# Six attention and FFN layers on 8 cores: tiles worked in pairs, PSUM banks by tile parity, array rows alternated

## The diff under test

The layer stage now runs 12 iterations over pairs of tiles, a = 2n and b = 2n+1. The eight banks have no fixed owner: which bank a product of a tile goes to depends on the tile's parity. Most buffers between engines (scaled Q and K, transposed Q, probabilities, transposed probabilities, values in windows, attention) exist twice, by parity. The output product, the FFN's transposes, its normalisation scale, its up and down products, Gelu and the residual adds work on 256 tokens at once. The copies of transposed probabilities are all ScalarE's; before, VectorE had half of them. Q is weighed after K's projection in another order, the factor 8 of the scores is folded into the norms of Q, and ScalarE switches tables once per pair each way. The products of scores and of the mix alternate between the even head (rows 0 to 63) and the odd head (rows 64 to 127) at each product. The weights of a layer are loaded in two parts at other steps. The first two stages are as before.

```diff
+TWO = 2 * P
-        qk_ps = [mem.bank(f"qk{j}") for j in range(2)]
-        ring = [mem.bank(f"ring{j}") for j in range(4)]
-        ffn_x, ffn_gate = mem.bank("ffn_x"), mem.bank("ffn_gate")
+        ps = [mem.bank(f"b{k}") for k in range(8)]
+        PROJ = {Q: ((2, 3), (0, 1)), K: ((0, 1), (4, 5))}
+        TURN = {Q: ((2, 3), (4, 5)), K: ((0, 1), (4, 5))}
+        VALUE, SCORE, MIX = ((6, 7), (6, 7)), ((0, 1), (4, 5)), ((2, 3), (6, 7))
+        PROBS, ATT = ((6, 7), (6, 7)), ((2, 3), (6, 7))
+        OUT, NORM, UPS, DOWNS = ps[6], ps[4], (ps[7], ps[5], ps[2]), ps[3]
...
         def _(pe):
+            def project(m, w, j):
+                if m >= TILES:
+                    pe.wait_ge(x0_out, m // 2 - 1)
+                if w == K and m >= 2:
+                    pe.wait_ge(shifted[j], m - 1)
+                elif w == Q and m % 2:
+                    pe.wait_ge(squared[K][j], m)
...
                 for q in range(PAIRS):
                     for g in range(TILES):
-                        mm = pe.matmul(ring[h][WIN * g:WIN * g + WIN, q * 64:q * 64 + 64],
...
+                        for h in range(2):
+                            mm = pe.matmul(to[h][WIN * g:WIN * g + WIN, q * 64:q * 64 + 64],
+                                           tokens(qT, h)[:, m % 2, q, WIN * g:WIN * g + WIN],
+                                           tokens(kT, h)[:, q, first + WIN * g:first + WIN * g + 2 * WIN],
+                                           start=False, stop=True, skip_group_check=True)
...
+            def mix(m, j):
...
+                for q in range(4 * j, 4 * j + 4):
+                    for g in range(TILES):
+                        for h in range(2):
+                            mm = pe.matmul(to[h][WIN * g:WIN * g + WIN, q * DH:q * DH + DH],
+                                           tokens(pT, h)[:, m % 2, q, WIN * g:WIN * g + WIN],
+                                           tokens(val, h)[:, m % 2, g, q * DH:q * DH + DH],
                                            start=True, stop=True, skip_group_check=True)
...
+                for q in range(4 * j, 4 * j + 4):
+                    mm = pe.matmul(OUT[:, LOW], w_o[:, l % 2, q, :], aT[:, q, :], start=(q == 0), stop=(q == PAIRS - 1),
+                                   skip_group_check=True)
...
-            for n in range(-2, STEPS + 1):
-                score(n, 0)
-                score(n, 1)
...
+            for n in range(-1, STEPS // 2 + 1):
+                a, b = 2 * n, 2 * n + 1
+                score(a)
+                ffn_turn_back(n - 1)
+                project_v(b, 0)
+                ffn_up(n - 1, 0)
+                ffn_up(n - 1, 1)
+                ffn_down(n - 1, 0)
+                ffn_up(n - 1, 2)
+                ffn_down(n - 1, 1)
+                project_v(b, 1)
+                ffn_down(n - 1, 2)
+                turn(b, K, 0)
+                turn(b, K, 1)
+                project(a + 2, K, 0)
+                project(a + 2, K, 1)
+                project(a + 2, Q, 0)
+                turn_probs(a, 0)
+                project(a + 2, Q, 1)
+                turn(b, Q, 0)
+                turn(b, Q, 1)
+                project_v(a + 2, 0)
+                score(b)
+                mix(a, 0)
+                turn_probs(a, 1)
+                project(b + 2, Q, 0)
+                project(b + 2, Q, 1)
+                mix(a, 1)
+                turn_probs(b, 0)
+                turn_probs(b, 1)
+                project(b + 2, K, 0)
+                mix(b, 0)
+                mix(b, 1)
+                project(b + 2, K, 1)
+                turn_att(a, 0)
+                turn_att(b, 0)
+                turn_att(a, 1)
+                turn_att(b, 1)
+                project_out(n, 0)
+                turn(a + 2, Q, 0)
+                project_out(n, 1)
+                turn(a + 2, Q, 1)
+                turn(a + 2, K, 0)
+                ffn_turn(n)
+                turn(a + 2, K, 1)
+                project_v(a + 2, 1)
...
         def _(eng):
+                if there(n - 1) and there(n):
+                    switch_to(ACT.Exp, 2 * (n - 1) + 1)
...
+                if there(n):
+                    switch_to(ACT.Gelu, 2 * n)
...
         def _(dve):
+            for n in range(-1, STEPS // 2 + 1):
+                a, b = 2 * n, 2 * n + 1
+                ffn_normalise(n - 1)
+                maxima(a, 0)
+                norm_sums(b, Q)
+                gated_product(n - 1, 0)
+                maxima(a, 1)
+                gated_product(n - 1, 1)
+                shift(a, 0)
+                gated_product(n - 1, 2)
+                shift(a, 1)
+                add_ffn(n - 1)
+                sums(a, 0)
+                sums(a, 1)
+                weigh(a + 2, K, 0)
...
         def _(pool):
+            for n in range(-1, STEPS // 2 + 1):
+                a, b = 2 * n, 2 * n + 1
+                rotate(b, Q, 1)
+                reciprocal_norms(b, K)
+                scale_to_one(b, K, 0)
+                scale_to_one(b, K, 1)
+                reciprocal_norms(b, Q)
+                scale_to_one(b, Q, 0)
+                scale_to_one(b, Q, 1)
+                rotate(a + 2, K, 0)
+                rotate(a + 2, K, 1)
...
+                rotate(b + 2, K, 0)
+                rotate(b + 2, K, 1)
+                rotate(b + 2, Q, 0)
                 reciprocal_deviation(n)
```

More of the change, by code:

```diff
@@ L1032, in layers @@
         x0_in = s("x0_in")
+        two = lambda name: (s(name + "0"), s(name + "1"))
         both = lambda name: (s("q_" + name), s("k_" + name))
[L1035 to L1038, removed]
-        scores = s("scores")
-        topped, shifted, summed, inverted = s("topped"), s("shifted"), s("summed"), s("inverted")
@@ L1050, in layers @@
[L1050 to L1057, removed]
+        both_two = lambda name: (two("q_" + name), two("k_" + name))
+        proj, squared, weighed, rotated, scaled, turned = (
+            both_two(x) for x in ("proj", "squared", "weighed", "rotated", "scaled", "turned"))
@@ new lines, in layers @@
+        norms, floored, rnorm = (both(x) for x in ("norms", "floored", "rnorm"))
+        qT_out, kT_out = two("qT_out"), two("kT_out")
+        scores = s("scores")
+        topped, shifted, exped, summed = two("topped"), two("shifted"), two("exped"), two("summed")
+        inverted = s("inverted")
+        v_proj, v_taken = two("v_proj"), two("v_taken")
+        v_out = (two("v_out_even"), two("v_out_odd"))
+        p_turned, p_out, mixed = two("p_turned"), two("p_out"), two("mixed")
+        att_out = tuple(s(f"att_out{k}") for k in range(3))
@@ L1066, in layers @@
         cut = lambda a, j: a[:, j * BANK:(j + 1) * BANK].rearrange("p (h d) -> p h d", d=HALF)
+        some = lambda j: slice(4 * j, 4 * j + 4)
         block = ctx.enter_context(nc.Block())
@@ L1107, in project @@
                 l, at = layer_of(m), column(m)
[L1108 to L1132, removed]
+                pe.wait_ge(shared.qkv_in[l % 2], 16 * loads_of(l))
+                if m >= TILES:
[4 more added lines that the diff above has]
+                    pe.wait_ge(squared[K][j], m)
+                c0 = w * INNER + j * BANK
+                pe.matmul(ps[PROJ[w][m % 2][j]][:], x0[:, at:at + P], w_qkv[:, l % 2, c0:c0 + BANK],
+                          start=True, stop=True).then_inc(proj[w][j], 1)
             def project_v(m, h):
@@ L1142, in turn_q, with turn @@
-            def turn_q(m):
+                pe.matmul(ps[VALUE[m % 2][h]][:], x0[:, at:at + P], w_qkv[:, l % 2, c0:c0 + BANK],
+                          start=True, stop=True).then_inc(v_proj[h], 1)
+            def turn(m, w, j):
                 if not exists(m):
                     return
[L1145 to L1150, removed]
-                turn(Q, 0)
@@ L1153, in score @@
-            def score(m, h):
+                pe.wait_ge(scaled[w][1], m + 1)
+                if w == K and m % 2 == 0:
+                    pe.wait_ge(weighed[Q][j], m + 2)
+                elif w == K and m >= 3:
+                    pe.wait_ge((xn_ready, gated)[j], (m // 2, len(CHUNKS) * (m // 2 - 1) + 2)[j])
+                elif w == Q and m % 2:
+                    pe.wait_ge(kT_out[j], m + 1)
+                elif w == Q and m >= 2:
+                    pe.wait_ge(aT_out[j], m - 1)
+                for q in range(4 * j, 4 * j + 4):
+                    tp = pe.transpose(ps[TURN[w][m % 2][j]][:, q % 4 * P:q % 4 * P + P],
+                                      qkr[:, m % 2, w, q * P:(q + 1) * P], shared.ident[:])
@@ L1154, in score @@
+                tp.then_inc(turned[w][j], 1)
+            def score(m):
                 if not exists(m):
                     return
-                if m == 0 and h == 0:
-                    pe.wait_ge(mask_done, TILES)
-                if h == 0:
-                    pe.wait_ge(qT_out, 2 * m + 2)
-                    pe.wait_ge(kT_out, 2 * m + 2)
```

(184 more changed lines are left out.)

633 lines of the change are left out of this document (281 added, 352 removed).

## What the kernel has to compute

```python
def attn_layer(x, Wqkv, qs, ksc, Wo):
    qkv = x @ Wqkv                               # 128 -> 3 * 1024
    q, k, v = heads(qkv)
    q = l2norm(q) * qs
    k = l2norm(k) * ksc
    q = q * cos * scale + rotate_half(q) * sin * scale
    k = k * cos / scale + rotate_half(k) * sin / scale
    # windows of 32 queries see their own and the previous 32 keys
    sim = einsum('bhwie,bhwje->bhwij', bq, bk2) * 8.0
    sim = where(mask, -big, sim)
    attn = softmax(sim, -1)
    out = einsum('bhwij,bhwje->bhwie', attn, bv2)
    return out.reshape(b, n, 1024) @ Wo

def ffn_layer(x, g, bln, W1, b1, W2, b2):
    xn = (x - mu) / sqrt(var + 1e-05) * g + bln
    hg = xn @ W1 + b1                            # 128 -> 2 * 341
    a, gate = split(hg, 2, -1)
    return a * gelu(gate) @ W2 + b2
# per layer: x = x + attn_layer(...of shifted x); x = x + ffn_layer(...of x)
```

## Where the time went without the edit

| | before |
|---|---|
| time, median of 3 (lowest to highest) | 806.01 us (800.35 to 806.47) |
| span of the profiled execution, slowest core (the time of that execution) | 803.6 us |
| spans of the 8 cores | 790.4 to 803.6 us |
| TensorE matmul busy | 672.7 us (84%), 8880 instructions |
| VectorE busy | 568.1 us (71%) |
| ScalarE busy | 414.3 us (52%) |
| GpSimd busy | 411.2 us (51%) |
| granted TensorE clock, mean of the core | 0.916 |

### Its profile

One profiled execution on the slowest core, in us unless ns is written; L12 is line 12 of the kernel. 1 busy time (PEld: TensorE's weight loads), 2 busy tenths in 40 slices (PEclk: granted clock), 3 DMA queues, 4 the chain that ended last, 5 costly groups with the idle time before them and its releaser, 6 DMA issues.

```text
span 803.6 us, 21892 instructions; the slowest of 8 cores (790.4 to 803.6 us)
## 1 busy us (share of the span) xinstructions
PE 672.7 (84%) x8880; PEld 439.0 (55%) x8880; DVE 568.1 (71%) x1264; ACT 414.3 (52%) x852; POOL 411.2 (51%) x317
## 2 busy tenths in 40 slices
PE   2753768999999567999989998899999999999985
PEld 1311323544554325666666666666666766676674
DVE  4799532346566466888878888688888778887864
ACT  2522632334544255666665666466666566656654
POOL 1143000000000089978877788677887778777720
PEclk9965885579999879999999999999999999999998
DMA  8900000000000201222252224322242215121220
GB/s 234 304 1 0 1 4 0 1 1 1 1 1 0 71 3 51 54 56 55 54 183 58 55 55 132 105 55 55 70 171 56 54 43 197 44 57 44 52 66 26
DMA packets 24580, 49.63 MB, mean 62 GB/s; under 512 B 4832, under 2 KB 8928, under 8 KB 23584
## 3 DMA queue, kind: packets, MB, share of 16 engines
q1 hardware_dynamic: 23520, 47.18, 19.9%
q10 hardware_dynamic: 960, 1.06, 0.5%
HBM read 22.92 MB, written 0.26 MB: 29 GB/s over the span
## 4 chain that ended last, share of the span: by engine, by line
PE 44%; ACT 8%; issue 8%; DVE 3%; POOL 2%; DMA 1%; SPq 0%; POOLq 0%; DVEq 0%; ACTq 0%
PE lay_qk L1118 10%; PE lay_ring L1220 6%; PE lay_ring L1166 5%; PE lay_ring L1140 5%; PE lay_ring L1123 4%; ACT L1331 3%; PE lay_ring L1177 3%; PE lay_ffn_gate L1247 3%; PE lay_ffn_x L1247 2%; PE lay_ffn_x L1257 2%; PE lay_ring L1194 1%; ACT lay_gate L1374 1%; PE lay_ring L1162 1%; ACT lay_xn L1363 1%; ACT lay_aT L1354 1%
## 5 line engine op out<-in xcount | busy, mean ns | idle before, releaser
L1588 POOL TENSOR_TENSOR lay_rn<-lay_n2c,all_minus_half 128x16 f32<-128x16 f32 x48 | 139.4, 2904 | 33.2 <-DVE lay_n2c L1412 33.2
L1597 POOL TENSOR_TENSOR lay_qka<-lay_qkc,lay_qks 128x512 f32<-128x512 f32 x96 | 120.0, 1271 | 68.1 <-DVE lay_qks L1426 68.1
L1118 PE MATMUL lay_qk<-all_w_qkv,all_x 128*128 128x512 f32 x192 | 95.9, 622 | 6.7 <-DVE lay_qks L1426 5.4
L1608 POOL TENSOR_TENSOR lay_qkr<-lay_qka,lay_rn 128x512 f32<-128x512 f32 x96 | 98.5, 1046 | 0.2
L1294 ACT ACTIVATE lay_sq<-lay_qk 128x512 f32<-128x512 f32 x96 | 57.1, 597 | 66.1 <-PE lay_qk L1118 66.1
L115 POOL TENSOR_TENSOR lay_ln_rstd<-lay_ln_vareps,all_minus_half 128x4 f32<-128x4 f32 x1 | 1.0, 1007 | 158.9 <-DVE lay_ln_vareps L109 158.9
L1331 ACT ACT_TABLE_LOAD x54 | 69.3, 1283 | 1.0
L1426 DVE TENSOR_TENSOR lay_qkc<-lay_qk,lay_cos 128x512 f32<-128x512 f32 x96 | 65.2, 679 | 6.1 <-POOL lay_sin L1578 4.2
L1426 DVE TENSOR_TENSOR lay_qks<-lay_qk,lay_sin 128x512 f32<-128x512 f32 x96 | 65.2, 679 | 0.0
L1220 PE MATMUL lay_ring<-lay_aT,all_w_o 128*128 128x128 f32 x384 | 50.5, 287 | 15.9 <-ACT lay_aT L1354 15.9
L1123 PE MATMUL lay_ring<-all_ident,lay_qkr 128*128 128x128 f32 x384 | 56.1, 280 | 8.9 <-issue 3.1
(11 more groups left out here) (212 smaller groups left out, 1321.7 us busy)
## 6 DMA issues: line engine op xcount, KB each, us to landing
lay_val<-lay_v_tok SPq DMA_DIRECT2D x144, 128.0 KB, 2.5
all_w_qkv<-w_qkv SPq DMA_DIRECT2D x6, 1536.0 KB, 8.0
lay_val<-lay_v_tok SPq DMA_DIRECT2D x94, 64.0 KB, 2.0
all_w_o<-w_o SPq DMA_DIRECT2D x6, 512.0 KB, 8.9
all_w_heads<-w_heads SPq DMA_DIRECT2D x1, 2048.0 KB, 14.3
all_w<-w SPq DMA_DIRECT2D x6, 341.0 KB, 7.6
all_w<-w SPq DMA_DIRECT2D x6, 192.0 KB, 9.3
rwkv_w_kvr<-w_kvr SPq DMA_DIRECT2D x1, 768.0 KB, 13.3
```

The source lines that it names most:

```text
L1118: pe.matmul(qk_ps[j][:], x0[:, at:at + P], w_qkv[:, l % 2, c0:c0 + BANK], start=True, stop=True).then_inc(proj[w], 1)
L1588: pool.tensor_tensor(rn[:, w, :], n2c[:, w, :], shared.minus_half[:, 0:HEADS], ALU.pow).then_inc(rnorm[w], 1)
L1597: pool.tensor_tensor(half(qka[:, w, :], j), half(qkc[:, w, :], j), half(qks[:, w, :], j), ALU.add).then_inc(rotated[w], 1)
L1608: pool.tensor_tensor(heads(qkr[:, w, :])[:, :, j * HALF:(j + 1) * HALF], cut(qka[:, w, :], j), rn[:, w, :].unsqueeze(2).to_broadcast([P, H ...
```

## Measured

Change in run time: -2.9%.

The changed kernel takes 783.63 us (median of 4 runs, 780.99 to 787.66) against 806.24 us before: ratio 0.971, interval 0.964 to 0.978, so 22.6 us or 2.9% faster. This ratio and those that follow leave out the executions in which the cores of one half of the chip had a lower granted clock than the rest and took longer. The likeliest time had been put at 760 us, a gain of 46 us: the way was right, the size half of what was expected.

What follows compares the result with a forecast made beforehand. TensorE was taken to bound the layer stage, at 18.0 us a step after the change; 24 steps times 2.1 us saved, less about 4 us for filling and draining: 806 - 50 + 4 = 760 us, range 725 to 800.

Steps and rivals of the forecast that it cites:

- Alternating the array rows: Scores and mix on TensorE: even and odd heads alternating let both array halves work together, saving 1.1 of a possible 2.1 us a step.
- Wider products: TensorE's products and transposes: made twice as wide, they save gaps, estimated at 0.5 us a step.
- Idle time: TensorE's idle 1.7 us a step: falls to 1.3 through one table load less in the chain and fewer bank waits.
- Table loads: ScalarE, ahead of the output product: one of two 1.28 us loads leaves the chain, counted within idle falling to 1.3 us.
- The feared FFN chain: Each pair: TensorE waits for scaled keys and serial FFN, 4 us more idle, about 825 us; slower by over 1% 0.10.

## Looking back

### Why the prediction was right in its way and too large in its size

The forecast was 760 us, 46 us faster; measured were 783.6 us, 22.6 us faster, inside the range of 725 to 800.

**The cause of the outcome.** The layer stage is bound by TensorE. The change took 672.7 - 649.0 = 23.7 us off its matmul time on the slowest core, mostly in the small products of scores and mix (100.6 to 80.0 us). Its idle time should have fallen as well, and didn't: 130.9 us before, 132.5 us after. (In the mean of six cores matmul time fell by 30.4 us, from 665.6 to 635.2, and idle time by 2 us, from 132.6 to 130.6.) That is because TensorE stands still at the ends of blocks of 256 of its instructions while the next block is fetched: 36.1 us in all on the slowest core against 11.9 before, 31.7 against 14.0 in the mean of six. With half as many, twice as wide small products the standstill went, idle time fell to 110.0 us in the mean of six cores, and the kernel took 732 us, though it left part of the work out. Of the 51 us that this is less, some 20 are the small products themselves and some 20 idle time; the other 10 are spread over TensorE's other products and not explained.

**Alternating the array rows: right mechanism, size too large.** The prediction took 1.1 us a tile, 26 us in all. The halves of the array do work side by side: the scores went from 2.19 to 1.53 us a tile, the mix from 47.9/24 = 2.00 to 42.6/24 = 1.78. The Trainium skill, page "TensorEngine Tiling (Array Packing)", section "Tiling Modes", says that tiles of the array can load weights and multiply in parallel; the trace agrees, though far from twice as fast. With the heads in turn again and all else kept, the small products took 94.2 us against 78.7 on cores with a like clock, and the kernel about 792 us. Alternation is worth 15 us of TensorE's time and about 9 us of the whole (0 to 17 by the intervals); pairs and the new order brought the other 14 us or so.

**It needs the new order.** The prediction treated the two parts as if they added up. With the alternation alone put into the old kernel, it took about 843 us, 4.7% longer than before: VectorE can no longer work on the even heads while TensorE makes the odd ones, and TensorE waited 20.1 us (before 0.2) for exponentials in 320 us. In the pair order TensorE has the previous pair's FFN, the other tile's transposes and three projections between the scores of the first tile and the transpose of its probabilities, and behind the scores of the second tile the mix of the first and two projections. No wait for exponentials is left among TensorE's waits there.

**Wider products: about right.** 0.5 us a tile was taken. In the mean of six cores all of TensorE's matmul time outside scores and mix fell by 30.4 - 20.8 = 9.6 us, 0.4 a tile. On the slowest core it fell by only 23.7 - 20.6 = 3.1 us, with a granted clock of 0.906 there after the change against 0.916 before. The output product shows where it comes from: 50.5 us in 384 records before, 46.3 us in 192 after. The columns that stream stay the same.

**Idle time: the step that failed.** A fall from 1.7 to 1.3 us a tile was expected, 10 us in all, from a table load less in the chain ahead of the output product and from fewer waits on banks. The old kernel's longest waits did go: TensorE waited 10.7 us for the transposed attention, ahead of the output product, and 8.2 us for the FFN's normalised input in 320 us, and neither is left among its waits. But the standstill on instructions was not thought of. The old trace had it, as 3.1 + 4.9 us of idle time put down to "issue"; the changed kernel has 15.2 + 5.9 us ahead of mix and scores. More of it comes with the new order, which sets the scores of one tile next to the mix of the other, than with the alternation: in the mean of six cores it was 14.0 us before, 25.2 with the new order and the heads in turn, and 31.7 with the change.

**The slowest core** gained less than the others: 22 us in the profiled runs, against 32 us in the mean of the eight (797.0 to 765.0) and 34 in the median. After the change it had a granted clock of 0.906, and the median core 0.926. The prediction had no term for that, and why the clock was lower was not tried.

**Table loads: minor.** Switching ScalarE's tables twice as often in the new kernel gave 787.8 us, 4 us by medians and up to 10 by ratios. They had stood in the old chain, but are off most of it now.

**The feared FFN chain.** The prediction's slower case was that TensorE would wait for the serial FFN work of each pair. That cost little: 4 us among TensorE's waits in 320 us (2.5 for the gated product, 1.4 for the normalised tile).

**What stays open.** Whether an order exists that avoids both the standstill and the waits: putting other products between the small ones cut the standstill to 9.5 us, but let 27 us of waits for ScalarE and VectorE in, and took about 796 us. So what the standstill alone costs is not measured: the kernel that was rid of it with a gain also had half the small products. Also, cores of one run differ more after the change (756.5 to 781.5 us, before 790.4 to 803.6).

### What to carry to other kernels

Count instructions, not only columns, where many small products stand together: on the slowest core of the changed kernel, the 13 blocks of 256 TensorE instructions that ran in under 3.4 us left holes of 0.1 to 3.0 us behind them, 1.9 in the mean, and none of the 29 that took over 8 us left more than 0.4. The profile shows them only as "issue". Fewer, wider instructions helped twice, in the holes and in the products. And before finishing two halves at once instead of one after the other, see which engine starts on the first half: overlap within TensorE can undo overlap between the engines, unless other work stands between the product and its consumer's result.

### What the runs showed of the hardware that was not expected

- A fetch of 16 KB of instructions, which is 256 of them, took 0.9 to 1.6 us on TensorE's instruction queue on the slowest core of the changed kernel. From its start to the next TensorE record it was up to 2.9 us (500.02 to 502.94 us), while a block of 256 that was nearly all small products ran in 1.34 to 1.44 us.
- Products of 64 rows by 32 columns with 64 moving columns cost 78.7 us for 3072 + 3072 records, those with 128 columns 58.9 us for half as many, with eight places in the array used in turn. So they are bound in part by something per instruction, not by columns. Head after head, with four places in turn, it was 94.2 against 74.0 us.
